# Two cross-attention layers on one core: the order of scores, value bursts and exponentials in the first layer

## The edit

Six rows of the step tables change; each has a part for the first layer and one for the second, and only the first layer's differ. Halves are scored in pairs at steps 0, 4, 8 and 12, the query scores follow in pairs one step later, and the value bursts go from steps 5 and 11 to 6 and 10. At step 6 the code has `turn_max` ahead of `times_values`. On ScalarE the exponentials take another order, and the copy of the values goes from step 12 to 10. VectorE's and GpSimd's tables stay.

```diff
-BY_KEY_AT = ((0, 2, 4, 6, 8, 10, 12, 14), (0, 0, 4, 4, 8, 8, 12, 12))
-BESIDE = ((0, 3, 3, 4, 8, 9, 12, 14), (1, 1, 5, 5, 9, 9, 13, 13))
+BY_KEY_AT = ((0, 0, 4, 4, 8, 8, 12, 12), (0, 0, 4, 4, 8, 8, 12, 12))
+BESIDE = ((1, 1, 5, 5, 9, 9, 13, 13), (1, 1, 5, 5, 9, 9, 13, 13))
 PE_TURN_O, PE_TURN_VALUES, PE_Q1 = ((9, 9), (15, 12), 15)
-PE_PV = ((5, 5, 11, 11), (2, 2, 10, 10))
+PE_PV = ((6, 6, 10, 10), (2, 2, 10, 10))
 PE_OUT = (15, 14)
-EXP_AT = ((8, 2, 4, 12, 15, 10, 12, 14), (0, 2, 4, 6, 8, 10, 12, 14))
-ACT_TAKE, ACT_COPY, ACT_HI = ((6, 6), (12, 10), 15)
+EXP_AT = ((6, 2, 7, 11, 15, 9, 13, 14), (0, 2, 4, 6, 8, 10, 12, 14))
+ACT_TAKE, ACT_COPY, ACT_HI = ((6, 6), (10, 10), 15)
```

## The computation

```python
logits = jnp.einsum('bhqd,bhkd->bhqk', q_h, k_h) * scale
text_out = jnp.einsum('bhqk,bhkd->bhqd', jax.nn.softmax(logits, axis=-1), v_h)
scores = jnp.einsum('bhqd,bhkd->bhqk', q_h, ip_k_h) * scale
fused = scores + SEM_SCALE * sem[:, None, :, :]          # first layer only
ip_probs = jax.nn.softmax(fused, axis=-1)
ip_probs = ip_probs * spatial_mask[None, None, :, None]  # first layer only
ip_out = jnp.einsum('bhqk,bhkd->bhqd', ip_probs, ip_v_h)
out = (text_out + ip_out) @ Wout + bout + residual       # heads merged
```

## Baseline

| what | value |
|---|---|
| three runs, median (lowest, highest) | 839.09 us (838.68, 839.71) |
| profiled execution: time, span | 840.47 us, 838.7 us |
| granted TensorE clock, mean | 0.985 |
| TensorE matmuls busy, share of span | 762.2 us, 91% |
| VectorE busy | 615.6 us, 73% |
| ScalarE busy | 533.4 us, 64% |
| GpSimd busy | 358.4 us, 43% |
| 250 to 350 us (first layer): TensorE, VectorE, ScalarE, GpSimd busy | 87.99, 83.56, 72.72, 65.61 us of 100 |
| 540 to 640 us (second layer): the same | 97.25, 79.15, 69.44, 33.65 us of 100 |

### One profiled run, no edit

How to read it: one execution, slowest core, us unless ns; L and a number is a source line. 1 busy time by engine, 2 the same in 40 slices (tenths; PEclk the granted TensorE clock), 3 DMA queues, 4 the chain that set the end, 5 groups by cost and what they waited for, 6 DMA issues and landing times.

```text
span 838.7 us, 18625 instructions
## 1 busy us (share of the span) xinstructions
PE 762.2 (91%) x5872; PEld 421.7 (50%) x5872; DVE 615.6 (73%) x1569; ACT 533.4 (64%) x1139; POOL 358.4 (43%) x829
## 2 busy tenths in 40 slices
PE   6999999878888888888888888899999999999996
PEld 4666766524454444444454444445545545455453
DVE  6444444388978888888879888777787887878871
ACT  2444443337767777676777777767667667667674
POOL 1222222236657665676657566633232332323321
PEclk9999999869999999999999999999999999999998
DMA  8999999953333325243433431233332232332311
GB/s 244 333 315 300 299 313 336 315 198 99 90 108 100 123 80 158 65 117 93 137 99 104 138 96 52 64 107 94 99 89 79 80 88 72 87 84 76 87 29 28
DMA packets 94348, 114.80 MB, mean 137 GB/s; under 512 B 8349, under 2 KB 73885, under 8 KB 94237
## 3 DMA queue, kind: packets, MB, share of 16 engines
q1 hardware_dynamic: 94260, 113.72, 45.0%
HBM read 59.80 MB, written 49.96 MB: 131 GB/s over the span
## 4 chain that ended last, share of the span: by engine, by line
PE 55%; issue 21%; POOL 8%; ACT 8%; DVE 7%; SPq 1%; DMA 1%; POOLq 0%; ACTq 0%; DVEq 0%
PE pv_bank L746 16%; PE by_key L728 14%; PE by_query L699 10%; ACT probs L933 6%; PE by_key L733 4%; PE pv_bank L756 3%; POOL probs L474 3%; DVE probs L1102 3%; PE misc L792 2%; POOL probs L530 2%; DVE fused L1073 1%; ACT sums L951 1%; PE misc L783 1%; PE misc L811 1%; PE misc L812 1%
## 5 line engine op out<-in xcount | busy, mean ns | idle before, releaser
L933 ACT ACTIVATE probs<-by_key 128x512 f32<-128x512 f32 x400 | 219.4, 590 | 62.4 <-PE by_key L728 49.1
L728 PE MATMUL by_key<-qs,ks 120*128 120x256 bf16 x1280 | 229.3, 276 | 7.2 <-DVE mx L1073 1.7
L699 PE MATMUL by_query<-ks,qs 96*128 96x512 bf16 x640 | 207.8, 386 | 4.2 <-DVE mx L1073 4.2
L933 ACT ACTIVATE probs<-probs 128x512 f32<-128x512 f32 x240 | 144.6, 622 | 70.8 <-DVE probs L1102 62.6
L746 PE MATMUL pv_bank<-probs,vtile 128*32 128x256 f32 x2560 | 171.1, 385 | 0.8 <-ACT probs L933 0.8
L1076 DVE TENSOR_REDUCE mx<-by_query 128x2 f32<-128x870 f32 x160 | 168.9, 1056 | 0.0
L728 PEld LDWEIGHTS by_key<-qs,ks 120*128 120x128 bf16 x1280 | 99.8, 98 | 136.6 <-issue 66.4
L517 POOL TENSOR_TENSOR weighed<-weighed,mask_sb 128x64 f32<-128x64 f32 x80 | 23.4, 292 | 266.7 <-DVE weighed L1086 266.7
L1065 DVE TENSOR_REDUCE mx<-by_query 128x2 f32<-128x154 f32 x320 | 100.9, 315 | 38.7 <-PE by_query L699 34.5
L746 PEld LDWEIGHTS pv_bank<-probs,vtile 128*32 128x32 f32 x2560 | 67.1, 109 | 85.8 <-issue 32.5
L1073 DVE CUSTOM_DVE_ANT_0 fused<-by_query,ctx_sb 128x435 bf16<-128x435 f32 x160 | 92.0, 604 | 0.0
(11 more groups left out here) (117 smaller groups left out, 955.7 us busy)
## 6 DMA issues: line engine op xcount, KB each, us to landing
ks<-k_stack SPq DMA_DIRECT2D x80, 288.0 KB
k_stack<-probs SPq DMA_DIRECT2D x48, 384.0 KB, 4.3
qs<-q_stack SPq DMA_DIRECT2D x80, 144.0 KB
sem_k_dram<-probs SPq DMA_DIRECT2D x16, 512.0 KB, 4.6
sem_k<-sem_k_dram SPq DMA_DIRECT2D x12, 512.0 KB, 5.2
k_stack<-probs SPq DMA_DIRECT2D x48, 96.0 KB, 3.1
q_stack<-probs SPq DMA_DIRECT2D x24, 192.0 KB, 2.2
q_stack<-q_parts SPq DMA_DIRECT2D x24, 192.0 KB, 3.2
```

What stands on the lines that cost most here:

```text
L699: mm = pe.matmul(by_query_bank[j % 2][:, t, :], qs[0:MROW, g, j, t * P:(t + 1) * P], ks[0:MROW, g, j, :], start=True, stop=True)
L728: mm = pe.matmul(o[:, c * S:(c + 1) * S], ks[0:KROWS, g, j, k * P:(k + 1) * P], qs[0:KROWS, g, j, :], start=(not here or c == 0), stop=not ...
L933: act.activation(place, src, ACT.Exp, scale=SCALE).then_inc(probs_ready.sem, 1)
```

## Timing with the edit

Slower: a run takes 0.79% more time than it did.

The changed kernel takes 845.74 us (four runs, 845.23 to 846.44) against 839.19 us before (838.68 to 839.71): 1.0079 times as long, 95% interval 1.0061 to 1.0096. It is slower by 6.5 us, clear of the noise; the prediction was 857 us, 18 us slower.

The account below looks back on a forecast made before the run. The prediction took the round from half 6 through VectorE, GpSimd and the turn to bound the kernel: 0.7 us more in each of 40 groups, 28 us, less 10 us back, so 839 + 18 = 857 us, range 842 to 872.

Parts of the forecast that it names:

- The gain that was there to lose: First layer, TensorE's wait for ScalarE's copied values: 1.09 us a group, 44 us over 40 groups if nothing else bound.
- The prediction's way to the other side: GpSimd's split comes earlier than read, TensorE isn't held at the turn, about 812 us; faster in all 0.16.
- The length of the plain round: First layer, half 6 to next half 6: 8.2 us plus the first value burst's 0.95, about 9.15 us.
- ScalarE's order, the rival: Experiments' main rival: ScalarE's new order, half 0's exponential waiting for GpSimd ahead of its copies, sets the group; no chance given.
- the size of what groups 1 and 2 give back: Output and query projections at step 15, two groups in five, lie in slack ahead of the turn: estimated 10 us back.

## Afterwards

### Why the direction was right and the size wrong

**The main cause.** The changed kernel is 6.5 us slower because the change puts the first value burst of a group behind the turn of the maxima on TensorE. That lengthens a dependence round which had some 0.2 us to spare before and now limits a plain group (one without projections): score of half 6, VectorE's additions, maxima and weighing, GpSimd's join and split, turn of the maxima, first burst, scores, second burst, half 6 again. From half 6 to the turn it takes 5.50 us (5.72 before, where the turn came a little after its data); from the turn to half 6 it takes 3.68 us instead of 2.66. The changed kernel's plain groups take 9.18 us where they took 8.38 to 8.54. Over 26 plain groups in the layer that is some 19 us; groups 1 and 2 of seven items, which carry the projections of the item before, became 13 us shorter, and 6 us are left. That this is the cause is shown from three sides: with the burst alone put back ahead of the turn the kernel took 830.8 us instead of 845.7; with the burst alone put behind the turn in the kernel before it took 855.9 us instead of 840.6, with plain groups of 9.17 us; and with the burst left there, but GpSimd's split of the maxima taken ahead of its join, plain groups fell to 8.26 us and the kernel to 815.3 us. (The kernel before took 839.2 to 840.6 us beside these runs.)

**The gain that was there to lose.** The prediction first counted TensorE's wait of 1.09 us a group for the copied values, 44 us in all, as gone, and then said it would come back at the turn. The wait for the values is gone, and TensorE waits 0.74 us ahead of the turn in a plain group. This was right. The prediction's way to the other side, a split so early that TensorE isn't held at the turn, 812 us, isn't what the change does; with the split taken ahead of the join the kernel did take 815.3 us.

**The length of the plain round.** The prediction took the round of before without its slack, 8.2 us, and added the burst's 0.95, about 9.15 us; measured 9.18 us. The sum came from one timeline: most links started 0.1 to 0.2 us behind the end of the one before, so they could be added. This was right.

The Trainium skill's page "PSUM — Partial Sum Buffer", in "Engine vs sequencer instructions", says that matmuls start and complete in program order and that the other compute engines' queues are first in, first out. For TensorE the changed kernel's trace agrees: the exponentials which the first burst reads had ended at 319.42 us (316.93 + 2.49) and the weighing for which it also waits at 320.08, and yet it began at 322.23 us, right behind the turn at 322.01.

**ScalarE's order, the rival.** In the changed kernel ScalarE waits 49.9 us in 280 for GpSimd's additions, the largest new wait on it; the exponential of half 0, which waits there, now stands ahead of its copies. With that exponential put back behind the copies of halves 3 and 4 the wait left the list and the time stayed, 844.1 us, with plain groups of 9.18 us. A large wait on an engine off the round cost nothing. It became the limit only once the burst was back ahead of the turn and out of the round (half 6 then waits 0.34 us for ScalarE's copy).

**The step that failed: the size of what groups 1 and 2 give back.** The prediction charged 0.7 us to each of 40 groups, 28 us, and estimated 10 us back because the output and query projections would lie in the slack ahead of the turn. The mechanism was right and the term too small: in each of seven items the two groups with projections, 1 and 2, took 0.54 and 1.30 us less than before instead of 0.73 us more, 3.3 us an item, 23 us in all. In the kernel before, the timeline of groups 1 and 2 had the price written out:

```profile
327.80 0.63 PE L783 MATMUL misc<-id_f,o_sb 128*128 128x128 f32 x4 [0.24 <-issue]
...
332.16 0.44 PE L756 MATMUL pv_bank<-id_f,sums 128*128 128x128 f32 x2 [1.06 <-ACT sums L951]
332.43 1.25 PE L792 MATMUL misc<-wo_sb,oT 128*128 128x160 f32 x8
333.52 0.38 PE L728 MATMUL by_key<-qs,ks 120*128 120x256 bf16 x2
...
338.07 0.63 PE L802 MATMUL misc<-id_f,y_sb 128*128 128x128 f32 x4 [0.29 <-ACT mrow L946]
...
342.71 0.60 PE L811 MATMUL misc<-x_sb,wq_sb 128*128 128x256 f32 x2
...
344.44 0.38 PE L728 MATMUL by_key<-qs,ks 120*128 120x256 bf16 x2
```

The output projection takes 1.09 us from its start to the next score (332.43 to 333.52), the query projection 1.73 us (342.71 to 344.44), and TensorE idles 0.24 and 0.29 us ahead of the two turns of outputs (L783, L802): together 3.35 us. Before, all of it was paid: with 0.46 us for each turn, group 1 comes to 8.46 + 1.09 + 0.24 + 0.46 = 10.25 us and group 2 to 8.46 + 1.73 + 0.29 + 0.46 = 10.94 us, where they took 10.23 and 10.92. TensorE waits 1.06 us for the copied values there (332.16), and the projections follow that wait. In the changed kernel the same work stands between half 6 and a turn that waits anyway:

```profile
331.19 0.28 PE L769 MATMUL misc<-id_b,mpart 128*128 128x128 bf16 x2 [0.75 <-POOL mpart L508]
...
333.77 0.60 PE L783 MATMUL misc<-id_f,o_sb 128*128 128x128 f32 x4
...
336.41 1.34 PE L792 MATMUL misc<-wo_sb,oT 128*128 128x160 f32 x8
337.59 0.60 PE L728 MATMUL by_key<-qs,ks 120*128 120x256 bf16 x4
...
340.88 0.28 PE L769 MATMUL misc<-id_b,mpart 128*128 128x128 bf16 x2 [0.62 <-POOL mpart L508]
...
345.00 0.61 PE L728 MATMUL by_key<-qs,ks 120*128 120x256 bf16 x4
...
350.50 0.29 PE L769 MATMUL misc<-id_b,mpart 128*128 128x128 bf16 x2
```

The output projection at 336.41 costs nothing: the turn at 340.88 still waits 0.62 us. The query projection between 345.00 and 350.50 uses up the whole wait, but from half 6 to the turn it is 5.50 us, as in a plain group. Only the turn of the outputs at 333.77, 0.54 us to the next burst, lies in the round, so group 1 takes 9.18 + 0.51 = 9.69 us. Moving both projections between the turn and half 6 put 1.24 and 1.88 us back on the two groups and took the kernel to 866.2 us. The estimate of 10 us had not been worked out from rows; these rows would have given 3.35 x 7 = 23 us, and the sum 28 - 23 = 5 us slower, beside 6.5 measured.

**The first item.** It has no projections to give back, and from its first turn on it grew by 3.5 us: its four groups took 7.30, 9.62, 10.77 and 9.19 us instead of 8.08, 8.60, 8.29 and 8.45. Four plain groups at 0.73 us are 2.9 us of that. In the group of 10.77 us the granted clock read 0.50 (1.2 of 2.4 GHz) from 200.5 to 202 us, behind a turn that had waited 1.20 us. That this wait brought the clock down is not shown: in the kernel with the exponential of half 0 put back behind the copies the same turn waited 1.20 us too, the clock there read 1.00, and the group took 9.18 us.

### What to carry to other kernels

When a wait is taken away, follow the next longest round of dependences through all engines' program orders and add its links before counting the gain; what is moved between the point where the round's work arrives late (here, the turn) and the point where the round starts anew (here, half 6) is paid in full, and what stands on the other side, where the engine waits anyway, is free as far as that wait reaches. Work out what rare stages (here, projections in two groups of five) pay in either round from their own rows, since a change of the binding round makes some work free and other work dear. The cheapest cure may be the order of small work on an engine with little to do: taking GpSimd's split ahead of its join saved 30 us.

### What the runs showed of the hardware

A busier TensorE was not a faster kernel. Over seven items of the first layer, from turn to turn and so the same work, before and changed (columns as in the section on the result):

```profile
216.68:542.68 326.00, 283.74 (x2411) 154.19 (x2408) 273.27 (x876) 238.14 (x490) 210.52 (x407) 1.00 0.36 102
...
218.81:546.99 328.18, 294.12 (x2408) 150.89 (x2409) 272.05 (x875) 238.66 (x490) 210.77 (x407) 1.00 0.35 102
```

The same matmuls count as busy for 294.1 us instead of 283.7, 89.6% of the time instead of 87.0%, while the kernel was slower. The Trainium skill's page "Perfetto Trace Analysis", in "Identifying the Most-Contended Engine", says that matmul busy time is no good measure of the distance to the limit, because matmuls are pipelined; this case agrees. The share of time for weight loads, one of the two measures which the page offers instead, fell from 47.3% to 46.0%, the way of the speed.
